# Transposes one slot later, another order of the first query and hidden loads, and operand loads held at column ends

**Profile.** The page is one execution under the profiler, slowest core; times in us unless marked ns, Lnnn a source line. Parts: engine busy times, 40 slices in busy tenths (PEclk is TensorE's granted clock), DMA queues, the critical chain, the costliest instruction groups (busy, mean ns, idle before and its releaser), DMA issues.

```text
span 4722.0 us, 80275 instructions; the slowest of 8 cores (4680.1 to 4722.0 us)
## 1 busy us (share of the span) xinstructions
PE 4535.0 (96%) x24339; PEld 2159.5 (46%) x24339; DVE 2924.8 (62%) x5153; ACT 1484.5 (31%) x3462; POOL 1200.1 (25%) x1318
## 2 busy tenths in 40 slices
PE   5899999999799999998899999989999999999999
PEld 3444444444344444443455555534444444444444
DVE  6655555546555555555566666656766776766776
ACT  3333333332223333333877777701100100100110
POOL 1100000001000000001555555602521440432243
PEclk9999999999899999999999999999999999999999
DMA  8756677677999999986266777697886888779786
GB/s 205 184 140 165 158 159 159 152 172 200 225 212 219 211 210 213 210 210 199 94 227 232 248 246 249 218 306 236 260 267 232 258 254 272 242 242 291 237 260 209
DMA packets 443866, 1024.84 MB, mean 217 GB/s; under 512 B 31104, under 2 KB 234432, under 8 KB 429248
## 3 DMA queue, kind: packets, MB, share of 16 engines
q1 hardware_dynamic: 268128, 697.76, 46.0%
q0 software_dynamic: 140576, 221.29, 24.7%
q10 hardware_dynamic: 34752, 100.67, 6.1%
HBM read 828.76 MB, written 285.21 MB: 236 GB/s over the span
## 4 chain that ended last, share of the span: by engine, by line
PE 86%; DMA 8%; issue 2%; DVE 2%; ACT 1%; SPq 1%; POOL 0%; DVEq 0%; ACTq 0%; POOLq 0%
PE ps L621 39%; PE ps L657 31%; PE ps L702 7%; DMA y<-acc 2%; PE ps L750 2%; PE ps L679 2%; PE ps L686 2%; PE ps L768 2%; DMA ring<-w2s 1%; PE ps L729 1%; DMA xr<-xnT_d 1%; DMA wraw<-wq 1%; DMA wr_d<-wraw 1%; DMA xs<-x 0%; DMA w2raw<-wo 0%
## 5 line engine op out<-in xcount | busy, mean ns | idle before, releaser
L657 PE MATMUL ps<-ring,hS 128*128 128x512 bf16 x5120 | 1118.6, 381 | 17.0 <-DVE acc L1095 16.7
L621 PE MATMUL ps<-xr,wsum 128*128 128x512 f16 x4032 | 917.5, 383 | 56.0 <-DVE wsum L833 50.5
L657 PEld LDWEIGHTS ps<-ring,hS 128*128 128x128 bf16 x5120 | 502.4, 98 | 628.4 <-issue 30.4
L1100 DVE SCALAR_TENSOR_TENSOR acc<-ps,gcol,acc 128x512 f32<-128x512 f32 x704 | 520.8, 747 | 317.2 <-PE ps L657 315.7
L621 PEld LDWEIGHTS ps<-xr,wsum 128*128 128x128 bf16 x4032 | 393.6, 99 | 544.7 <-issue 90.7
L621 PE MATMUL ps<-xT,wsum 128*128 128x512 f16 x2688 | 635.0, 379 | 3.1 <-DVE ps L888 3.1
L1170 ACT ACTIVATE hst<-ps,b1T 128x512 bf16<-128x512 f32 x512 | 351.8, 687 | 868.7 <-DVE m2c L899 398.5
L1525 POOL TENSOR_SCALAR p_sb<-p_sb,rinv 128x272 bf16<-128x272 bf16 (+2 forms) x512 | 491.2, 960 | 363.1 <-DVE rinv L1019 361.8
L1558 POOL TENSOR_TENSOR acc<-acc,base 128x512 f32<-128x512 f32 x256 | 348.5, 1361 | 884.5 <-DVE acc L1100 788.7
L1273 ACT ACTIVATE base<-base,s1c,s0c 128x512 f32<-128x512 f32 x128 | 100.0, 809 | 1420.8 <-PE ps L657 1041.6
L657 PE MATMUL ps<-ring,hT 128*128 128x512 bf16 x2048 | 447.2, 379 | 0.1
(11 more groups left out here) (114 smaller groups left out, 4992.5 us busy)
## 6 DMA issues: line engine op xcount, KB each, us to landing
ring<-w2s SPq DMA_DIRECT2D x672, 512.0 KB, 6.1
h_d<-hst SPq DMA_DIRECT2D x128, 512.0 KB, 8.2
wraw<-wr_d POOLq DMA_DIRECT2D x122, 512.0 KB, 6.5
hT<-h_d ACTq DMA_DIRECT2D x120, 512.0 KB, 6.7
w2s<-w2sum SPq DMA_DIRECT2D x40, 1280.0 KB, 15.4
wr_d<-wraw SPq DMA_DIRECT2D x42, 1024.0 KB, 10.7
wraw<-w POOLq DMA_DIRECT2D x64, 512.0 KB, 9.7
w2raw<-w POOLq DMA_DIRECT2D x32, 1024.0 KB, 14.5
```

The lines of the kernel that those rows point to most:

```text
L621: i = e.matmul(f1_bank(p, m)[:], w, moving[m][:, :, c, :], start=(c == 0 and m not in (6, 7)), stop=(c == 7), skip_group_check=m in (6, 7))
L657: i = e.matmul(ps_f[k][:], a[:, c, s * 128:(s + 1) * 128], ring2[tile % RS][:, c % 4, :], start=(c == 0 and m not in (6, 7)), stop=(c == 7 ...
L1100: ins = e.scalar_tensor_tensor(out, ps, g[:, r:r + 1], out, ALU.mult, ALU.add)
```

**Starting point.**

| what | value |
| --- | --- |
| time, median of 3 (lowest to highest) | 4727.59 us (4717.23 to 4751.24) |
| the profiled execution's own time | 4723.73 us |
| its span, slowest core (all cores) | 4722.0 us (4680.1 to 4722.0) |
| TensorE busy | 4535.0 us (96%) |
| VectorE, ScalarE, GpSimd busy | 2924.8, 1484.5, 1200.1 us |
| granted TensorE clock, core 3 | 0.989 |
| HBM read and written | 828.76 and 285.21 MB, 236 GB/s over the span |
| chain that ended last | PE 86%, DMA 8%, issue 2%, DVE 2%, ACT 1% |

**Reference program.**

```python
xn = layernorm(x)                         # x: (16, 2048, 2048)
# attention: 16 heads of 128; a query sees the 128 keys up to itself and keys 0 to 15
q = xn @ Wq; lat = xn @ Wkv               # lat: 512 wide
k, v = lat @ Wk, lat @ Wv
att = softmax(mask(q @ k.T * 128**-0.5)) @ v @ Wo
# expert choice: half of the rows of a group of 4096 pass a feed-forward
w, idx = top_k(xn @ router_weight + router_bias, K)
ffn = xn.at[idx].add(sigmoid(w) * (gelu(xn[idx] @ w1 + b1) @ w2 + b2))   # w1: 2048x8192
out = x + att + ffn
```

**Modification.** The transposes of a head are issued three slots behind its scores instead of two, its attended sum and output copy four instead of three. SyncE issues the first queries behind two ring tiles instead of eight. Of the first hidden rows, one quadrant (1 MB, a semaphore of its own) and the first two operands are loaded in the last period of the ring; the other three quadrants (3 MB) and four more operands are issued once the ring's last tile has been. From the second row block on, the operand loads 8 and 12 of its first `G`, and so all behind them, wait until the former block's stores have landed.

```diff
@@ -441,6 +441,7 @@
 
 
     l_ring2 = [sem("l_ring2_%d" % j) for j in range(RS)]
+    l_h0 = sem("l_h0")
     l_hT = [sem("l_hT%d" % j) for j in range(2)]
     v_S, t_f2, v_f2 = sem("v_S"), sem("t_f2"), sem("v_f2")
     l_base2 = [sem("l_base2_%d" % j) for j in range(3)]
@@ -646,7 +647,9 @@
                 else:
                     e.wait_ge(a_pT, N_IT)
                     e.wait_ge(a_av, N_IT)
-                if k == 0 and st == 0:
+                if k == 0 and G == 0 and st == 0:
+                    e.wait_ge(l_h0, 16)
+                if k == 0 and st == (0 if G else 2):
                     e.wait_ge(l_hT[G % 2], 128 * (G // 2 + 1))
                 if k == 0 and m in S_AT:
                     e.wait_ge(v_S, 5 * G + S_AT[m])
@@ -783,10 +786,10 @@
                 scores(it)
             for g, part, parts in P.parts.get((p, l), []):
                 dense(g, part, parts)
-            if 0 <= it - 2 < N_IT and p >= 0:
-                transpose_p(it - 2)
             if 0 <= it - 3 < N_IT and p >= 0:
-                attend(it - 3)
+                transpose_p(it - 3)
+            if 0 <= it - 4 < N_IT and p >= 0:
+                attend(it - 4)
         for G in range(NG):
             for st in range(7):
                 ffn2(G, st)
@@ -1047,6 +1050,8 @@
 
         def hidden_sum(G, m):
             h = hT[G % 2]
+            if G == 0:
+                e.wait_ge(l_h0, 16)
             a11, a12, a21, a22 = h[:, :, 0, 0], h[:, :, 1, 0], h[:, :, 0, 1], h[:, :, 1, 1]
             out = hS[S_BUF[m]][:]
             if m == 7:
@@ -1249,10 +1254,10 @@
                 if P.evac[g][0] == "A":
                     evict(g)
             before = P.finished((p, l))
-            if p >= 0 and 0 <= it - 2 < N_IT:
-                copy_pT(it - 2)
             if p >= 0 and 0 <= it - 3 < N_IT:
-                copy_out(it - 3)
+                copy_pT(it - 3)
+            if p >= 0 and 0 <= it - 4 < N_IT:
+                copy_out(it - 4)
 
         def load_hidden(G, n):
             if n == 0:
@@ -1421,7 +1426,8 @@
         load_latent(0)
         for n in range(RT):
             load_tile(n)
-        load_queries(0)
+            if n == 1:
+                load_queries(0)
         load_latent(1)
         store_result(NPOS - 1)
         e.wait_ge(t_f1, f1_done(NPOS - 1, 7))
@@ -1430,7 +1436,6 @@
                     in_=b2_d.partition_broadcast(128)).then_inc(l_b2, 16)
         parts = [(m, D) for m in range(NB) for D in range(2)]
         last_period = P.ring_period.index(NB)
-        OPERAND_AT = (9, 12, 15, 18, 21, 23)
         for n in range(RT, len(P.ring)):
             p = P.ring_period[n]
             while P.ring_end[n - RT] > U["wo", parts[0][0], parts[0][1], 5, 1] + 2:
@@ -1449,11 +1454,17 @@
             o = n - last_period - RT
             if o == 0:
                 e.wait_ge(t_av, N_IT)
-            if o >= 0 and o % 3 == 0 and o < 24:
-                e.dma_start(out=hT[0][:, o // 3].rearrange("p i k t -> p (i k t)"),
-                            in_=h_d[0, o // 3]).then_inc(l_hT[0], 16)
-            if o in OPERAND_AT:
-                load_operand(OPERAND_AT.index(o))
+            if o == 9:
+                e.dma_start(out=hT[0][:, :, 1, 1, :],
+                            in_=h_d[0, 0:8, :, 1536:2048].rearrange("n p t -> p n t")
+                            ).then_inc(l_h0, 16)
+            if o in (20, 23):
+                load_operand((20, 23).index(o))
+        for n in range(8):
+            e.dma_start(out=hT[0][:, n].rearrange("p i k t -> p (i k t)")[:, 0:1536],
+                        in_=h_d[0, n, :, 0:1536]).then_inc(l_hT[0], 16)
+        for n in range(2, 6):
+            load_operand(n)
         for m, D in parts:
             store_part(m, D)
         for n in range(6, 28 * NG):
@@ -1462,6 +1473,9 @@
                 e.wait_ge(st_part[1], 16 * NB)
             if n == 10:
                 e.wait_ge(st_part[2], 16 * NB)
+            if n // 28 % 4 == 0 and n // 28 > 0 and n % 28 in (8, 12):
+                for sl in range(4):
+                    e.wait_ge(st_y[sl + (4 if n % 28 == 8 else 0)], 16 * (n // 112))
             load_operand(n)
         for j in range(8):
             e.wait_ge(st_y[j], 16 * NFB)
```

**Predicted.** The prediction gave attention, the output projection's end and the column ends each their own limit, mainly waits and full DMA queues. It summed 4 + 1 + 12 + 15 = 32 us off 4727.6, so 4696 us, range 4674 to 4716.

**Outcome.** The kernel now needs 0.67% less time.

The changed kernel took 4687.07 us (median; 4685.38 to 4690.78, 4 runs), the kernel before on the same chip 4722.41 us (4713.41 to 4751.24, 4 runs). The ratio is 0.9933, 95% interval 0.9919 to 0.9947: 32 us less, give or take 7 (the two medians lie 35.3 us apart).

The account below looks back on a forecast made before the run.

Parts of the forecast that it names:

- the two large parts: The gains forecast at the end of the output projection, 12 us, and at the three column ends, 15 us.
- Column ends: At three column ends, holding operands lets result stores land earlier; TensorE waits 16.7 us for accumulators there: 15 us gained.
- The feared late operands: Adverse case: held operands start so late that each column end and the first product stall some 10 us; about 4735 us.
- Late projection: At the output projection's end, moving five megabytes out of a saturated queue cuts TensorE's 18.2 us tile waits: 12 us gained.
- 3 us that come back: In the first product, third and fourth operands land behind the moved rows and are needed after half its time: 3 us.
- Transposes one slot later: In attention, one more slot frees the 4.8 us GpSimd wait; the 19.9 us behind ScalarE's copy stays: 4 us gained.
- First queries: At attention's start, scores come earlier but VectorE still waits for the last result's store to land: 0 to 1 us gained.

**Why the prediction was right, and which terms were mis-sized.**

The time, 4687.07 us with a ratio of 0.9933, lies in the forecast range of 4674 to 4716 us, and the gain of 32 us is the one that was forecast. The mechanism named for the two large parts is the one that the runs show. But both terms were mis-sized, in opposite directions, so that the sum came so near is in part luck.

**Column ends, forecast 15 us: right mechanism, too small. This is the main cause of the outcome.** At three places, the ends of the first three row blocks of the second feed-forward product, the kernel stores 8 MB of results while SyncE loads operands through the same DMA engines, and the next row block may not overwrite accumulators before their store has landed. With the operand loads held until then, and nothing else changed, the kernel gained 23 us (ratio 0.9951, 0.9931 to 0.9971). With everything but the hold it gained nothing that can be told (0.9991, 0.9973 to 1.0009). With the hold alone the median landing of a store on the slowest core of before (core 3) fell from 24.9 to 15.9 us, and the wait of TensorE for accumulators, 16.7 us on that core, disappeared. The forecast took only that wait as the price. In fact stage three took 1572.7 us on that core and 1546.8 us with the hold alone: 25.9 us. Behind a wait the clock was low too: the granted clock from 3550 to 3560 us was 0.83. In the timeline before, 32 matmuls after a wait of 4.38 us took 8.75 us:

```profile
3540.86 7.07 PE L657 MATMUL ps<-ring,hS 128*128 128x512 bf16 x32 [0.27 <-issue]
...
3552.30 8.75 PE L657 MATMUL ps<-ring,hS 128*128 128x512 bf16 x32 [4.38 <-DVE acc L1095]
```

The 32 ahead of it took 7.07 us. Behind the four waits of that core the 32 matmuls took 8.75, 9.87, 8.75 and 8.75 us, together 7.8 us more than four times 7.07; 16.7 + 7.8 = 24.5 of the 25.9 us (an estimate from these rows). The feared late operands did not come: with the hold alone all cores took 1546.8 or 1546.9 us for the stage.

**Late projection, forecast 12 us: right mechanism, too large.** Five megabytes of first hidden rows and operands leave a full queue at the end of the output projection, and the stretch between the last attended sum and stage three fell from 77.2 to 62.0 us (medians over the cores). The forecast set 15 us against 3 us that come back. The term that was mis-sized is what comes back: the first product waits 4.1 us, its next 32 matmuls take 8.86 instead of 7.07 us, and stage three takes 1552.8 us (median) where it took 1546.9 with the hold alone. In the timeline after:

```profile
3123.99 7.07 PE L660 MATMUL ps<-ring,hT 128*128 128x512 bf16 x32
3135.15 8.86 PE L660 MATMUL ps<-ring,hT 128*128 128x512 bf16 x32 [4.10 <-DMA ring<-w2s]
```

4.1 + 1.8 = 5.9 us come back, and 15 - 6 = 9 us are left (an estimate from these rows). Made alone this part was not told from nothing (0.9995, 0.9971 to 1.002); that interval contains a gain of 9 us, and does not show it.

**A step the forecast did not have: the column ends do not cost the same on all cores.** Take the cores in pairs (0 and 1, 2 and 3, and so on). Before, cores 1, 3, 5 and 7 reached stage three at 3137 to 3141 us and needed 1567 to 1573 us for it; cores 0, 2, 4 and 6 reached it at 3120 to 3125 us and needed 1547 to 1558 us. With the first queries alone moved, the late cores were 1, 2, 4 and 6, and the long third stages, 1565 to 1570 us, were theirs again. The column ends hit the core that comes late, which is the one that the metric takes. That is why the hold counts in full, and part of why all else alone, which brought the fastest core to 4660.8 us, left the slowest at 4714.9 us in its profile. With the hold the third stage is even (1550.6 to 1553.2 us in the changed kernel). Why one core of a pair comes late, and why its stores then land later, was not tried.

**Transposes one slot later, forecast 4 us: about right in size, one step off.** TensorE's wait of 4.8 us for GpSimd went, as forecast. The wait for ScalarE's copy was to stay at 19.9 us; it grew, to 21.9 us in the changed kernel and 22.1 us with the later transposes alone. The distance between a head's output copy and the transposes that wait for it is the same two slots, so slack against the scores does not reach it; the numbers of waits (41 for ScalarE and 12 for GpSimd before, 50 for ScalarE with the later transposes alone) suggest that what GpSimd no longer holds is now in part held by ScalarE. Made alone, the stretch from first scores to last attended sum fell from 843.2 to 840.9 us (medians over the cores), 2 to 3 us.

**First queries, forecast 0 to 1 us: right.** Counted from the second stage's first matmul on the slowest core of each kernel, the scores came at 10.9 us instead of 18.8, but VectorE's first memset, ahead of its work on them, at 25.0 instead of 21.5. It waits for the landing of the last hidden result's store, which is still issued behind the same tiles, queries and latents. Why the store landed later, and not only as late, stays open. Made alone the part changed nothing (0.9992, 0.9973 to 1.0012), with the wait for queries down from 11.7 to 3.2 us and the wait for exponents up from 2.6 to 10.7 us. With everything changed and that store issued from ScalarE's queue, VectorE began at 12.2 us instead of 25.0, and the time from the second stage's first matmul to the first attended sum fell from 25.7 to 17.1 us (medians over the cores).

As measured, the four parts are 23 to 26, 9, 2 to 3 and 0 us. They add up to 34 to 38 us, inside the 32 us, give or take 7, of the whole.

**What to carry to other kernels.**

When stores that free a buffer and loads that are wanted later share saturated DMA engines, hold the loads until the stores have landed: it cost nothing here and took 25.9 us out of the third stage of the slowest core. Price such a stall by the length of the stage against an undisturbed core, not by the row of waits, which left out a third of it, and look at the late core of each pair. Before moving a load forward, look for the second condition of the same instruction or its successor: here the queries had 11.7 us of wait on them, and moved forward alone they gave none of it back.

**What the runs showed of the hardware.**

- Two queues share the DMA engines: with SyncE's loads held, the stores of ScalarE's queue landed in 15.6 to 18.1 us (median of each of the eight cores) instead of 20.2 to 24.9. In the full stretches shown (a DMA share of 0.97 to 1.06) the core moved 336 and 358 GB/s before and 302 to 399 GB/s after. The Trainium skill (DMA: Bandwidth & Descriptors, Bandwidth) puts a core's share at roughly 358 GB/s while both cores of an HBM domain stream. The full stretches shown agree in that they lie at it or below, but for one: 399 GB/s at the column end, while results were being stored. What the other core of the pair moved in those same microseconds is not shown.
- A wait of 4 us at full load costs more than itself: the 32 matmuls behind it took 8.75 and 8.86 us instead of 7.07, and the granted clock of the 10 us around it was 0.83 in both kernels, a mean between its levels of 2.4 and 1.2 GHz, after some 4 us in which TensorE had no matmul. The slowest matmul of stage three was 634 ns on the slowest core before and 379 ns with the hold alone, where no such wait was left.
- With no wait left, all eight cores ran the 7168 matmuls of stage three in 1546.8 or 1546.9 us, though their second stages ended at different times (3136 to 3159 us).
